# Head of a graph-layer kernel: unread products, the order of the first loads and of VectorE's preparation

## The edit

In the head the counts of unread products are lower ahead of the first transposes; W1 is loaded second, gamma, beta and x(0) ahead of W2, and x(1) ahead of the weights and biases of the second part; VectorE does `beta_product1` first and `spread_b_sum` and `g_low` later; TensorE's product for the beta term comes behind the first transposes of z. The written-out stages of graphs 0 to 6 have further steps in another order, on all engines; the loop is the same. The helper functions only change their place in the file.

```diff
 # SyncE, loads
             load_adj(0, 0)
+            load_w1()
             wd_row(0, 0)
             wd_diagonal(0, 0)
-            load_w1()
+            load_gamma_beta()
+            load_x(0, 0)
             load_w2()
-            load_x(0, 0)
-            load_gamma_beta()
             load_adj(1, 1)
+            load_x(1, 1)
             wd_row(1, 1)
             wd_diagonal(1, 1)
             load_w_and_biases()
-            load_x(1, 1)
...
             load_adj(7, 3)
-            sp.wait_ge(g_xb, 2)
             load_x(5, 1)
 # VectorE
+            beta_product1()
             gamma_product0()
             gamma_product1()
-            beta_product0()
             dve.wait_ge(gb_n, 2)
             g_mean_make()
             invert_d(0, 0)
-            dve.wait_ge(gm_ready, 1)
+            dve.wait_ge(v_di, 1)
+            make_dn(0, 0)
             centre_g()
             dve.wait_ge(a_u, 1)
             u_low(0, 0)
-            dve.wait_ge(v_di, 1)
-            make_dn(0, 0)
             dve.wait_ge(a_cg, 2)
             invert_cnt(1, 1)
-            beta_product1()
-            dve.wait_ge(s_id, 7)
-            dve.wait_ge(bb_n, 2)
-            spread_b_sum()
             dve.wait_ge(s_wb, 64)
             dve.wait_ge(p_r1, 1)
             z_bias1(0, 0)
-            dve.wait_ge(gg_hi, 1)
-            g_low()
+            beta_product0()
             dve.wait_ge(a_s, 2)
             s_low(1, 1)
             dve.wait_ge(p_r0, 1)
             z_bias0(0, 0)
             read_scalars(1, 1)
+            g_low()
+            dve.wait_ge(s_id, 7)
+            dve.wait_ge(bb_n, 2)
+            spread_b_sum()
+            dve.wait_ge(a_u, 2)
+            u_low(1, 1)
+            add_self(0, 0)
             dve.wait_ge(v_sc, 2)
             invert_d(1, 1)
-            dve.wait_ge(v_di, 2)
-            make_dn(1, 1)
-            add_self(0, 0)
-            dve.wait_ge(a_u, 2)
-            u_low(1, 1)
-            dve.wait_ge(a_v1, 1)
-            v_low1(0, 0)
             dve.wait_ge(a_v0, 1)
             v_low0(0, 0)
+            dve.wait_ge(a_v1, 1)
+            v_low1(0, 0)
 # TensorE
             pe.wait_ge(s_id, 7)
-            keep_busy(3, 29)
+            keep_busy(3, 14)
             pe.wait_ge(a_h, 1)
             transpose_h0()
-            keep_busy(3, 20)
+            keep_busy(3, 6)
             pe.wait_ge(a_ht, 1)
             pe.wait_ge(s_w1, 16)
             transpose_w1()
+            keep_busy(3, 15)
             pe.wait_ge(a_hb, 1)
-            pe.wait_ge(g_hb, 1)
+            pe.wait_ge(g_wl, 1)
             s_product(0, 0)
-            keep_busy(1, 31)
+            keep_busy(1, 28)
             pe.wait_ge(v_s, 1)
             pe.wait_ge(g_x, 1)
             u_product(0, 0)
             pe.wait_ge(a_h, 2)
             transpose_h1()
-            keep_busy(0, 9)
+            keep_busy(0, 13)
             pe.wait_ge(g_c, 1)
             transpose_g()
             pe.wait_ge(v_u, 1)
             r_product1(0, 0)
-            pe.wait_ge(b_c, 1)
-            bw_product()
             pe.wait_ge(a_hb, 2)
             pe.wait_ge(g_hb, 2)
             s_product(1, 1)
...
             pe.wait_ge(v_z0, 1)
+            transpose_z0(0, 0)
+            pe.wait_ge(gg_lo, 1)
             transpose_z1(0, 0)
-            transpose_z0(0, 0)
-            keep_busy(6, 6)
+            pe.wait_ge(b_c, 1)
+            bw_product()
             pe.wait_ge(v_u, 2)
             r_product1(1, 1)
             pe.wait_ge(v_v0, 1)
             transpose_h2()
+            pe.wait_ge(v_v1, 1)
             w_product(0, 0)
 # ScalarE
+            act.wait_ge(s_x[1], 16)
+            x_high(1, 1)
             act.wait_ge(a_bh, 2)
             hb_high(1, 1)
             act.wait_ge(g_ps, 1)
             g_high()
-            act.wait_ge(s_x[1], 16)
-            x_high(1, 1)
```

More of the change, by code:

```diff
@@ L210, in load_gamma_beta, with load_x, load_w2 @@
                 sp.dma_start(beta_b, row(beta, DH)).then_inc(s_gb, 16)
+            def load_x(g, j):
+                sp.dma_start(x_t[:, j], x[g].rearrange("(t p) c -> p t c", p=P)).then_inc(s_x[j], 16)
+            def load_w2():
+                sp.dma_start(W2n[:], W2.rearrange("(t p) d -> p t d", p=P)).then_inc(s_w2, 16)
             def load_w_and_biases():
@@ L299, in _ @@
             load_adj(10, 2)
+            sp.wait_ge(a_o, 1)
+            store(0, 0)
             load_x(8, 0)
@@ L395, in _, with be_low @@
             nc.gpsimd.tensor_copy(ident_bf[:], ident[:]).then_inc(s_id, 1)
+            def be_low(g, j):
+                j2 = j % 2
+                nc.gpsimd.tensor_tensor(Belo[:, j2], icnt[:, j2], Behi[:, j2].bitcast(F32), ALU.subtract).then_inc(g_bl, 1)
             def w_high(g, j):
@@ L399, in w_high, with hb_low @@
                 nc.gpsimd.tensor_tensor(HBhi[:, j2, :, C], wd_t[:, j, 0], ones_sq[:, 0:CT], ALU.mult).then_inc(g_wh, 1)
+            def hb_low(g, j):
+                j2 = j % 2
+                nc.gpsimd.tensor_tensor(HBlo[:, j2, :, 0:C], HT[:, j].bitcast(F32),
+                                        Belo[:, j2].unsqueeze(2).to_broadcast([P, CT, C]), ALU.mult).then_inc(g_hb, 1)
             def w_low(g, j):
@@ L512, in slot @@
                 w_low(t + 4, k)
+            pool.wait_ge(a_bh, 1)
+            be_low(0, 0)
             pool.wait_ge(s_wd[0], 32)
             w_high(0, 0)
+            pool.wait_ge(g_bl, 1)
+            hb_low(0, 0)
             pool.wait_ge(g_wh, 1)
             w_low(0, 0)
[L518 to L521, removed]
             pool.wait_ge(a_x, 1)
@@ L540, in _ @@
             weights_low()
+            make_dinv(0, 0)
             pool.wait_ge(b2_half, 1)
             x_bias(0, 0)
+            x_bias(1, 1)
+            pool.wait_ge(a_bh, 3)
+            be_low(2, 2)
+            pool.wait_ge(v_agv, 1)
+            v_rstd(0, 0)
+            pool.wait_ge(g_bl, 3)
+            hb_low(2, 2)
             w_low(2, 2)
-            pool.wait_ge(v_sc, 2)
-            make_dinv(1, 1)
             pool.wait_ge(s_wd[3], 32)
             w_high(3, 3)
[L548 to L553, removed]
             pool.wait_ge(a_w, 1)
@@ L556, in _ @@
             x_low(2, 2)
-            x_bias(1, 1)
+            make_dinv(1, 1)
+            pool.wait_ge(v_sc, 3)
+            make_dinv(2, 2)
             pool.wait_ge(a_bh, 4)
@@ L563, in _ @@
             y_rstd(0, 0)
+            w_low(3, 3)
             pool.wait_ge(g_rsy, 1)
             y_rstd_dinv(0, 0)
-            w_low(3, 3)
+            pool.wait_ge(a_nmy, 1)
+            y_shift_make(0, 0)
             pool.wait_ge(v_agv, 2)
@@ L587, in _ @@
             be_low(4, 0)
+            pool.wait_ge(a_nmy, 2)
             pool.wait_ge(g_rsy, 2)
+            y_shift_make(1, 1)
             y_rstd_dinv(1, 1)
@@ L601, in _ @@
             x_low(4, 0)
+            pool.wait_ge(v_agy, 3)
+            y_rstd(2, 2)
             pool.wait_ge(s_wd[1], 64)
             w_high(5, 1)
-            pool.wait_ge(v_agy, 3)
-            y_rstd(2, 2)
+            pool.wait_ge(v_agv, 4)
+            v_rstd(3, 3)
             pool.wait_ge(g_rsy, 3)
             y_rstd_dinv(2, 2)
-            pool.wait_ge(v_agv, 4)
-            v_rstd(3, 3)
             x_bias(4, 0)
+            pool.wait_ge(g_wh, 6)
             w_low(5, 1)
@@ L627, in _ @@
             w_high(6, 2)
-            o_rstd(0, 0)
+            pool.wait_ge(a_th, 2)
+            residual_add(1, 1)
             pool.wait_ge(v_agv, 5)
@@ L651, in _ @@
             make_dinv(5, 1)
+            o_rstd(0, 0)
             pool.wait_ge(v_ago, 2)
@@ L654, in _ @@
             x_bias(5, 1)
+            pool.wait_ge(g_rso, 1)
+            o_shift_make(0, 0)
+            pool.wait_ge(a_nmo, 2)
+            pool.wait_ge(g_rso, 2)
+            o_shift_make(1, 1)
             pool.wait_ge(v_agy, 5)
@@ L679, in _ @@
             x_bias(6, 2)
+            pool.wait_ge(v_ago, 3)
+            o_rstd(2, 2)
             pool.wait_ge(v_agv, 7)
             v_rstd(6, 2)
[L682 to L685, removed]
             y_rstd(5, 1)
+            pool.wait_ge(g_wh, 9)
             w_low(8, 0)
+            pool.wait_ge(a_bh, 9)
             be_low(8, 0)
@@ L1026, in hw_high, with y_negate_mean @@
                 nc.scalar.copy(hwhi[:, j2], hw[:, j2]).then_inc(a_w, 1)
+            def y_negate_mean(g, j):
+                j2 = j % 2
+                nc.scalar.activation(nm_y[:, j2], ag_y[:, j2, :, 0], ACT.Copy, scale=-1.0).then_inc(a_nmy, 1)
             def xd_high(g, j):
@@ L1045, in make_x1, with z_high @@
                 last.then_inc(a_x1, 1)
+            def z_high(g, j):
+                j2 = j % 2
+                nc.scalar.copy(zhi[:, j2].rearrange("p t c -> p (t c)"), ps[:, Z_BANK]).then_inc(a_z, 1)
             def tanh(g, j):
@@ L1169, in _ @@
             g_high()
-            act.wait_ge(s_x[1], 16)
-            x_high(1, 1)
             act.wait_ge(p_s, 2)
             s_high(1, 1)
+            act.wait_ge(s_wb, 64)
+            weights_high()
             act.wait_ge(s_adj[2], 16)
```

(226 more changed lines are left out.)

153 lines of the change are left out of this document (46 added, 107 removed).

## The computation

```python
H   = (adj != 0);  w = adj[0]                       # per graph
Dn  = 1 / (H @ w)          (0 where not positive)
Be  = 1 / H.sum(axis=0)    (0 where not positive)
S   = Dn * (H @ (Be * H.T))                         # hypergraph propagation
h   = layer_norm(relu(S @ x @ W1.T + b1), gamma, beta)
x1  = norm(x + (S @ h @ W2.T + b2) + x)             # first layer
A   = max(H, I);  dinv = A.sum(-1) ** -0.5
out = norm(x1 + tanh(dinv * A @ (dinv * (x1 @ W)) + b))
```

## Baseline

| | before |
|---|---|
| median of 3 runs | 439.2 us (438.79 to 439.23) |
| profiled execution, its own time | 438.76 us |
| its span in the trace | 436.6 us |
| TensorE busy (PE) | 424.4 us, 97% |
| VectorE busy (DVE) | 388.1 us, 89% |
| GpSimd busy (POOL) | 355.0 us, 81% |
| ScalarE busy (ACT) | 339.5 us, 78% |
| granted clock, mean | 0.996 |

### Its profile

The page is one execution under the profiler, slowest core; times in us unless marked ns, Lnnn a source line. Parts: engine busy times, 40 slices in busy tenths (PEclk is TensorE's granted clock), DMA queues, the critical chain, the costliest instruction groups (busy, mean ns, idle before and its releaser), DMA issues.

```text
span 436.6 us, 9811 instructions
## 1 busy us (share of the span) xinstructions
PE 424.4 (97%) x3247; PEld 403.1 (92%) x3247; DVE 388.1 (89%) x1087; ACT 339.5 (78%) x838; POOL 355.0 (81%) x522
## 2 busy tenths in 40 slices
PE   7999999999999999999999999999999999999993
PEld 7788999999999999999999999999999999999983
DVE  1977888998999899999999999999999998999996
ACT  5685777889788788778778877877887887877754
POOL 3577867989888889888888988888898888796863
PEclk9999999999999999999999999999999999999998
DMA  7706021233112233321323222122332322110012
GB/s 230 192 15 158 14 62 48 63 86 86 49 51 78 81 87 85 84 49 47 78 78 84 84 84 52 45 78 78 84 84 62 86 60 63 48 38 16 33 49 73
DMA packets 62190, 31.92 MB, mean 73 GB/s; under 512 B 35792, under 2 KB 61520, under 8 KB 62160
## 3 DMA queue, kind: packets, MB, share of 16 engines
q1 hardware_dynamic: 62160, 31.54, 26.7%
HBM read 19.33 MB, written 8.39 MB: 63 GB/s over the span
## 4 chain that ended last, share of the span: by engine, by line
PE 87%; DVE 5%; ACT 3%; SPq 2%; POOL 1%; issue 1%; DMA 1%; POOLq 0%; DVEq 0%; ACTq 0%
PE ps L2788 80%; PE ps L2867 3%; PE ps L2875 3%; PE ps L2799 1%; DMA x_t<-in_x_dram 1%; SPq L221 1%; SPq L220 1%; DVE zlo L1908 0%; ACT HT L965 0%; DVE a_pre L1914 0%; DVE res L1828 0%; POOL res L459 0%; DVE HT L1845 0%; DVE ulo L1814 0%; ACT xhi L988 0%
## 5 line engine op out<-in xcount | busy, mean ns | idle before, releaser
L459 POOL TENSOR_TENSOR res<-x,a_pre 128x512 f32<-128x512 f32 x31 | 40.2, 1296 | 12.5 <-ACT a_pre L1049 12.5
L439 POOL TENSOR_TENSOR hwlo<-hw,hwhi 128x512 fp32r<-128x512 f32 x31 | 40.2, 1297 | 8.6 <-ACT hwhi L1026 8.6
L451 POOL TENSOR_TENSOR xdlo<-xd,xdhi 128x512 fp32r<-128x512 f32 x31 | 40.3, 1301 | 3.4 <-ACT xdhi L1030 3.4
L417 POOL TENSOR_TENSOR xlo<-x_t,xhi 128x512 fp32r<-128x512 f32 x32 | 41.4, 1293 | 1.1 <-ACT xhi L988 1.0
L431 POOL TENSOR_TENSOR xb<-x_t,b_b 128x512 f32<-128x512 f32 x32 | 41.8, 1306 | 0.2 <-DVE ps L1884 0.2
L2788 PE MATMUL ps<-Ghi,vlo 128*128 128x256 f32 x256 | 40.8, 282 | 0.0
L2788 PE MATMUL ps<-Glo,vhi 128*128 128x256 f32 x256 | 40.8, 282 | 0.0
L2788 PE MATMUL ps<-W1hi,uhi 128*128 128x512 f32 x128 | 40.5, 398 | 0.3 <-DVE ulo L1814 0.3
L2788 PE MATMUL ps<-Ghi,vhi 128*128 128x256 f32 x256 | 40.6, 281 | 0.0
L435 POOL TENSOR_TENSOR rs_v<-ag_v,half_pow 128x2 f32<-128x2 f32 x32 | 24.0, 750 | 20.1 <-DVE ag_v L1871 20.1
L2788 PE MATMUL ps<-W1lo,uhi 128*128 128x512 f32 x128 | 40.3, 396 | 0.0
(11 more groups left out here) (177 smaller groups left out, 1561.1 us busy)
## 6 DMA issues: line engine op xcount, KB each, us to landing
adj_t<-in_adj_dram SPq DMA_DIRECT2D x32, 256.0 KB, 2.9
x_t<-in_x_dram SPq DMA_DIRECT2D x32, 256.0 KB, 3.2
out_dram<-out_t SPq DMA_DIRECT2D x31, 256.0 KB, 3.0
wd_t<-in_adj_dram SPq DMA_DIRECT2D x64, 1.0 KB, 2.7
z<-in_L_gnn_W_dram SPq DMA_DIRECT2D x2, 512.0 KB, 4.5
HTb<-Hb SPq DMA_TRANSPOSE x58, 2.4
b_b<-in_L_gnn_b_dram SPq DMA_DIRECT2D x2, 256.0 KB, 6.5
x<-in_L_gnn_gamma_dram SPq DMA_DIRECT2D x1, 256.0 KB, 5.9
```

The source lines that it names most:

```text
L417: nc.gpsimd.tensor_tensor(xlo[:, j2], x_t[:, j], xhi[:, j2].bitcast(F32), ALU.subtract).then_inc(g_x, 1)
L439: nc.gpsimd.tensor_tensor(hwlo[:, j2], hw[:, j2], hwhi[:, j2].bitcast(F32), ALU.subtract).then_inc(g_w, 1)
L451: nc.gpsimd.tensor_tensor(xdlo[:, j2], xd[:, j2], xdhi[:, j2].bitcast(F32), ALU.subtract).then_inc(g_xd, 1)
L459: nc.gpsimd.tensor_tensor(res[:, j2], x1[:, j], th[:, j2], ALU.add).then_inc(g_res, 1)
```

## On the chip

Change in run time: +0.57%.

| | before | after |
|---|---|---|
| median | 439.2 us (438.79 to 439.89, 6 runs) | 441.62 us (441.31 to 441.87, 6 runs) |
| profiled execution, its own time | 438.76 us | 441.84 us |
| its span | 436.6 us | 439.7 us |
| TensorE busy in the first 50 us | 45.39 us | 43.53 us |

The ratio of the times is 1.0057, 95% interval 1.0048 to 1.0067: the change made the kernel 2.4 us slower, outside the forecast range. The profiled executions are 3.1 us apart, somewhat more than the medians.

What follows compares the result with a forecast made beforehand. TensorE was taken as full from about 50 us, VectorE as pacing the head; 0.75 us gained is spent again on VectorE, zero to -0.5 us, plus a third of a late-bias loss: 439.3 us, range 437.9 to 440.7 us.

Steps and rivals of the forecast that it cites:

- a gain of 0.75 us: Head on TensorE: 14 unread products instead of 29 let the first transposes start 0.75 us earlier, passing down a serial chain.
- a term of 1.35 us for the spread: VectorE: spread_b_sum, taken as 1.35 us, moves with Glo's 1.21 us ahead of u_low(1) and v_low.
- The first transposes start 0.75 us earlier: Head on TensorE: with 14 unread products in front, the first transposes start near 4.3 us instead of 5.04 us.
- That passes down to u_product(0): Head: the chain from the first transposes through Slo to u_product(0) is serial, so the 0.75 us arrives there.
- strongest way to slower: Head: half rate (0.113 us a product) lasts longer, s_product(0) over 0.75 us later; with late biases, 440.4 us.
- VectorE's order costs as much as the head wins: VectorE until the last v_low: 25.4 us against 24.7 us before, w_product(0) unmoved near 25.5 us; the 0.75 us is spent.
- The late biases may hold z_bias1(0) until 17.7 us: Loads: x(1) goes ahead of weights and biases, so z_bias1(0) may wait from 16.3 to 17.7 us; a third allowed.
- TensorE is full from 50 us on, so only the head counts: From about 50 us TensorE has no gap and the loop is unchanged; only the head's shift changes the time.

## Afterwards

### Why the prediction was wrong

The main cause of the 2.4 us: VectorE's spread of b_sum, moved to where GpSimd does two additions on SBUF (the change also brought the second of them forward to there), is locked out by them and takes 2.60 us instead of the 0.47 us that it takes undisturbed, and TensorE waits 1.86 us for it. With the two additions held back, and nothing else changed, the changed kernel took 439.03 us instead of 441.62 us, the same as before within 0.1%, and r_product1(1) started at 23.38 us, 0.21 us earlier than before and 2.50 us earlier than in the changed kernel.

The prediction had both halves of its sum wrong: a gain of 0.75 us that did not arrive at u_product(0), and a term of 1.35 us for the spread, which took 2.60 us beside the two additions and takes 0.47 us alone.

- "The first transposes start 0.75 us earlier": right, 0.70 us.
- "That passes down to u_product(0)": this step failed. u_product(0) was forecast at about 10.9 us and came at 12.57 us, 0.90 us later than before (11.67 us). It came at 11.86 to 12.18 us in three kernels with the same head, so the miss stands, and its size varies. With fewer unread products ahead, TensorE ran at half the rate for longer: W1's transposes took 1.97 us instead of 1.04 us, and 15 unread products, newly put behind them, held s_product(0) until 9.21 us though its input was there at 8.22 us. The forecast had named the half rate as its strongest way to slower, at 440.4 us, and left it, with the 15 products, out of the sum. With the old counts put back in the changed kernel W1's transposes took 1.05 us and u_product(0) came at 11.93 us.
- "VectorE's order costs as much as the head wins": the cost was about the size forecast, 7.5 us from the start of s_low(1) to the end of the last v_low, against 7.4 us forecast and 5.1 us before. With no gain in front of it, it stood alone: s_low(1) started at 19.9 us, forecast 18.0 us, and the last v_low ended at 27.4 us, forecast 25.4 us. But the step was mis-read. The row of before, 1.35 us for the spread, was taken for the instruction's length and carried to the new place. It was a wait behind GpSimd even then. So was add_self(0) at 1.30 us, which took 0.41 us in the new order. The size was right by luck: it came out near only because the spread's wait grew by 1.25 us while the other's shrank by 0.89 us. Both lines stood beside a GpSimd instruction in the trace of before, and the second piece of add_self's kind, 0.41 us at 26.56 us of that same trace, showed the free duration. With the additions held back, the same stretch took 5.4 us in the new order.
- "The late biases may hold z_bias1(0) until 17.7 us": did not happen. z_bias1(0) waited 2.00 us, for TensorE's product, until 18.27 us. x(0) did land later than needed by ScalarE (a wait of 0.78 us until 9.68 us), but its low part was ready at 11.65 us and Slo only at 12.5 us, so that cost nothing. No wait of TensorE between 5 and 40 us is for a load.
- "TensorE is full from 50 us on, so only the head counts": right; it was busy for 10.00 of 10 us between 50 and 60 us in both. r_product1(1) was 2.29 us late and w_product(0) 2.30 us, and the median 2.4 us; this profile lost another 0.8 us before 50 us.

In the Trainium skill, SBUF — State Buffer, Who interferes with whom, VectorE and GpSimd share a pair of ports under an exclusive lock, held for a whole instruction; a tensor_scalar between SBUF tiles can take it, except in the form that also writes out its accumulator. The runs agree: beside the same two additions the spread took 2.60 us in the plain form and 0.34 us a piece with an accumulator written, and that kernel took 439.06 us. The page also has an instruction with two SBUF inputs contend with a GpSimd instruction that reads SBUF; add_self(0), which has two, took 1.30 us beside one and 0.41 us with GpSimd idle.

What stays open: what the counts cost of the 2.4 us. Only cutting the counts in the kernel before cost 2.6 us, but in its order of loads W1's transposes could start only at 7.11 us, after a wait of 1.51 us for W1, and not at 5.88 us as in the change. Restoring the counts in the changed kernel brought 0.3 to 0.6 us (441.04 us), in a profile in which a fall of the clock later took back part of it; restoring them with the additions held back brought a median of 438.53 us against 439.03 us, inside the intervals. No run of the changed order had the head at the full rate from the first transposes on, so what the earlier start is worth alone was not tried. Nor was GpSimd's second addition put back alone to where it stood before.

### What to carry to other kernels

Before a VectorE instruction is moved, take its duration where GpSimd is idle, and ask what GpSimd does where it goes: a row of 1.35 us may be 0.47 us of work and a wait. Let such an instruction stand where VectorE is idle anyway, hold GpSimd back, or write it in a form that doesn't need the shared ports; each of the three took back 2.2 to 2.6 us here. Look at the other engine's order too: here the change put a second GpSimd addition beside the moved instruction. Unread products that bridge a wait can be cut only if the products behind them still run at the full rate, and each one between a ready input and its product counts at the rate it then has.

### What the runs showed of the hardware

- Lockout has the length of the GpSimd instruction, not of the VectorE one: pieces of 0.28 us grew to 1.31 and 1.37 us beside additions of 1.27 us each. VectorE's ulo, with one of its two inputs in PSUM, was not held up: it took 0.69 us beside GpSimd's addition (with the accumulator form) and 0.68 us without one (with the additions held back).
- A lower clock level in the head shows in durations alone, so it is inferred. The first 29 unread products of the kernel before take 0.113 us each, the 31 from 9.96 us on 0.055 us each. In the changed kernel the granted clock reads 1.00 between 5 and 10 us, while W1's transposes take 1.97 us instead of 1.04 us. Between 26 and 29 us of the changed kernel with the old counts put back it reads 0.50 to 0.53, after a stand of 1.88 us; that is 1.2 GHz of 2.4 GHz. There a group of four 128x256 matmuls took 1.04 us instead of 0.64 us, and the next group started 0.85 to 1.00 us later instead of 0.48 to 0.56 us: durations grew as in the head. A stand of 1.86 us in the changed kernel brought no fall.
- The end of the slow stretch varied between kernels with the same start: s_product(0) began with a pair of 0.78 us in the changed kernel, 0.76 us with the additions held back, 0.49 us with the spread put back and 0.51 us with the accumulator form, and u_product(0) started at 12.57, 12.18, 11.97 and 11.86 us.
